# A second mixer in parts with y in two banks, and the attention's input prepared by pairs of tiles

## What was changed

Of half 1, the evacuation of `out`, the first product, the gelu and the second product are done in pairs of tiles (the first product of pair 1 goes to `bank[0][3]`). In both halves y lies in two banks, two tiles in each, and the statistics wait for y by pairs. `xh` is announced by pairs, turned into two banks, evacuated in two pieces and multiplied by pairs. GpSimd computes the power for y of half 1 ahead of the one for x1 of half 0, and one of six `keep_warm` matmuls behind the second mixer is left out.

```diff
+        def pair_cols(pair):
+            return slice(2 * P * pair, 2 * P * pair + 2 * P)
+        def y_bank(n):
+            return bank[n // HALF][n % HALF // 2][:, cols(n)]
+        def ln_bank(q, pair):
+            return bank[q][1 - pair][:, pair_cols(pair)]
+        def z_bank(q, pair):
+            return bank[q][3] if q == 0 or pair == 0 else bank[0][3]
...
             rstd_xh(0)
+            rstd_y(1)
             rstd_x1(0)
-            rstd_y(1)
             rstd_xh(1)
...
             def stats_y(q):
-                dve.wait_ge(y_ps, q + 1)
-                stats(lambda n: bank[q][0][:, cols(n)], 0, q, varA)
+                for n in tiles(q):
+                    dve.wait_ge(y_ps, n // 2 + 1)
+                    last = v.bn_stats(st[:, 0, n, :], y_bank(n))
+                link(last)
+                finish_stats(0, q, varA)
...
             def evac_out(q):
                 act.wait_ge(out_ps, q + 1)
-                a.activation(outT[:, q, :], bank[q][2], ACT.Identity, bias=bo).then_inc(outT_done, 1)
+                for c in ([slice(0, HT)] if q == 0 else [pair_cols(0), pair_cols(1)]):
+                    a.activation(outT[:, q, c], bank[q][2][:, c], ACT.Identity, bias=bo).then_inc(outT_done, 1)
                 a.activation(outT2[:, q, :], bank[q][2], ACT.Identity, bias=bo2).then_inc(outT_done, 1)
...
             def gelu_mixer(q):
...
+                for pair in range(2):
+                    act.wait_ge(z_ps, 2 + pair)
+                    a.activation(gT[:, 1, pair_cols(pair)], z_bank(1, pair)[:, pair_cols(pair)], ACT.Gelu, bias=vec("w1b")).then_inc(gT_done, 1)
...
             def evac_ln(q):
-                act.wait_ge(xhT_ps, q + 1)
-                a.activation(lnT[:, q, :], bank[q][1], ACT.Identity, bias=vec("l1b"), scale=vec("l1w")).then_inc(lnT_done, 1)
+                for pair in range(2):
+                    act.wait_ge(xhT_ps, 2 * q + pair + 1)
+                    a.activation(lnT[:, q, pair_cols(pair)], ln_bank(q, pair), ACT.Identity, bias=vec("l1b"), scale=vec("l1w")).then_inc(lnT_done, 1)
...
                 for n in tiles(q):
                     last = normalise(xh[:, q, cols(n)], z[:, n, :], 1, 2, n)
-                last.then_inc(xh_done, 1)
+                    if n % 2:
+                        last.then_inc(xh_done, 1)
...
             def mlp_in(q):
...
+                for pair in range(2):
+                    pe.wait_ge(outT_done, 3 + pair)
+                    t.matmul(z_bank(1, pair)[:, pair_cols(pair)], mixw[:, 2, :], outT[:, 1, pair_cols(pair)], start=True, stop=True).then_inc(z_ps, 1)
...
             def mlp_out(q):
-                pe.wait_ge(gT_done, q + 1)
-                for n in tiles(q):
-                    last = t.matmul(bank[q][0][:, cols(n)], gT[:, q, cols(n)], mixw[:, 3, :], start=False, stop=(n == HALF * q + HALF - 1))
-                last.then_inc(y_ps, 1)
+                for n in tiles(q):
+                    pe.wait_ge(gT_done, 2 + n % HALF // 2 if q else 1)
+                    last = t.matmul(y_bank(n), gT[:, q, cols(n)], mixw[:, 3, :], start=False, stop=(n % 2 == 1))
+                    if n % 2:
+                        last.then_inc(y_ps, 1)
...
             def transpose_xh(q):
-                pe.wait_ge(xh_done, q + 1)
-                transposes(bank[q][1], xh, q).then_inc(xhT_ps, 1)
+                for n in tiles(q):
+                    pair = n % HALF // 2
+                    pe.wait_ge(xh_done, 2 * q + pair + 1)
+                    last = t.transpose(ln_bank(q, pair)[:, P * (n % 2):P * (n % 2) + P], xh[:, q, cols(n)], idn)
+                    if n % 2:
+                        last.then_inc(xhT_ps, 1)
...
             def project_qkv(q):
-                pe.wait_ge(lnT_done, q + 1)
                 pe.wait_ge(att_loaded, 16)
                 for m in range(2):
+                    pe.wait_ge(lnT_done, 2 * q + m + 1)
...
-            keep_warm(bank[0][3], 6)
+            keep_warm(bank[0][3], 5)
             transpose_xh(0)
```

More of the change, by code:

```diff
@@ L583, in centre_y @@
                 for n in tiles(q):
-                    last = v.scalar_tensor_tensor(z[:, n, :], bank[q][0][:, cols(n)], moments[:, 0, n, 0:1], mixw[:, 4, :], ALU.subtract, ALU.mult)
+                    last = v.scalar_tensor_tensor(z[:, n, :], y_bank(n), moments[:, 0, n, 0:1], mixw[:, 4, :], ALU.subtract, ALU.mult)
                 last.then_inc(centred, 1)
@@ L830, in evac_out @@
                 act.wait_ge(out_ps, q + 1)
-                a.activation(outT[:, q, :], bank[q][2], ACT.Identity, bias=bo).then_inc(outT_done, 1)
+                for c in ([slice(0, HT)] if q == 0 else [pair_cols(0), pair_cols(1)]):
+                    a.activation(outT[:, q, c], bank[q][2][:, c], ACT.Identity, bias=bo).then_inc(outT_done, 1)
                 a.activation(outT2[:, q, :], bank[q][2], ACT.Identity, bias=bo2).then_inc(outT_done, 1)
             def gelu_mixer(q):
-                act.wait_ge(z_ps, q + 1)
-                a.activation(gT[:, q, :], bank[q][3], ACT.Gelu, bias=vec("w1b")).then_inc(gT_done, 1)
+                if q == 0:
+                    act.wait_ge(z_ps, 1)
+                    a.activation(gT[:, 0, :], bank[0][3], ACT.Gelu, bias=vec("w1b")).then_inc(gT_done, 1)
+                    return
+                for pair in range(2):
+                    act.wait_ge(z_ps, 2 + pair)
+                    a.activation(gT[:, 1, pair_cols(pair)], z_bank(1, pair)[:, pair_cols(pair)], ACT.Gelu, bias=vec("w1b")).then_inc(gT_done, 1)
             def evac_ln(q):
-                act.wait_ge(xhT_ps, q + 1)
-                a.activation(lnT[:, q, :], bank[q][1], ACT.Identity, bias=vec("l1b"), scale=vec("l1w")).then_inc(lnT_done, 1)
+                for pair in range(2):
+                    act.wait_ge(xhT_ps, 2 * q + pair + 1)
+                    a.activation(lnT[:, q, pair_cols(pair)], ln_bank(q, pair), ACT.Identity, bias=vec("l1b"), scale=vec("l1w")).then_inc(lnT_done, 1)
             def evac_qkv(q):
@@ L1043, in mlp_in @@
             def mlp_in(q):
-                pe.wait_ge(outT_done, 2 * q + 1)
                 pe.wait_ge(rot_done, 2 - q)
-                t.matmul(bank[q][3], mixw[:, 2, :], outT[:, q, :], start=True, stop=True).then_inc(z_ps, 1)
+                if q == 0:
+                    pe.wait_ge(outT_done, 1)
+                    t.matmul(bank[0][3], mixw[:, 2, :], outT[:, 0, :], start=True, stop=True).then_inc(z_ps, 1)
+                    return
+                for pair in range(2):
+                    pe.wait_ge(outT_done, 3 + pair)
+                    t.matmul(z_bank(1, pair)[:, pair_cols(pair)], mixw[:, 2, :], outT[:, 1, pair_cols(pair)], start=True, stop=True).then_inc(z_ps, 1)
             def mlp_skip(q):
-                pe.wait_ge(outT_done, 2 * q + 2)
+                pe.wait_ge(outT_done, 5 if q else 2)
                 pe.wait_ge(entered, q + 1)
                 for n in tiles(q):
-                    t.matmul(bank[q][0][:, cols(n)], outT2[:, q, cols(n)], idn, start=(n == HALF * q), stop=False)
+                    t.matmul(y_bank(n), outT2[:, q, cols(n)], idn, start=(n % 2 == 0), stop=False)
             def mlp_out(q):
-                pe.wait_ge(gT_done, q + 1)
                 for n in tiles(q):
-                    last = t.matmul(bank[q][0][:, cols(n)], gT[:, q, cols(n)], mixw[:, 3, :], start=False, stop=(n == HALF * q + HALF - 1))
-                last.then_inc(y_ps, 1)
+                    pe.wait_ge(gT_done, 2 + n % HALF // 2 if q else 1)
+                    last = t.matmul(y_bank(n), gT[:, q, cols(n)], mixw[:, 3, :], start=False, stop=(n % 2 == 1))
+                    if n % 2:
+                        last.then_inc(y_ps, 1)
             def transposes(bk, src, q):
```

## What the kernel has to compute

```python
# sequence mixer, out: [tokens, 128]
y = gelu_erf(out @ w1_w + w1_b)
y = y @ w2_w + w2_b + out
y = layernorm(y) * ln_g + ln_b
x = layernorm(x + y)
# attention over the sequences, mixture of experts
ln1 = layernorm(x) * ln1_weight + ln1_bias
q, k, v = split(ln1 @ qkv_weight.T)           # 16 heads of 8, 4 KV heads
probs = softmax(where(causal, q @ k.T / sqrt(8), min))
h = x + (probs @ v) @ proj_weight.T
ln2 = layernorm(h) * ln2_weight + ln2_bias
out = layernorm(x + h + moe(ln2))             # 8 experts, top 2
```

## The kernel as it stood

| what | value |
| --- | --- |
| time, median | 144.76 us |
| the profiled execution: its time, and its span on the slowest core (core 3) | 144.55 us, 142.6 us |
| busy share of the span: TensorE (PE), VectorE (DVE), ScalarE (ACT), GpSimd (POOL) | 87%, 73%, 45%, 36% |
| TensorE busy from 58.4 to 62.0 us on core 3 | 2.73 of 3.6 us |
| second mixer's gelu, ScalarE, 128x512 | 54.46 us, for 0.69 us |
| an evacuation of 128x512, and two of 128x256 one behind the other (ScalarE) | 0.69 us, 0.66 us |
| first experts' first product on TensorE | 80.11 us |

### Its profile

The page is one execution under the profiler, slowest core; times in us unless marked ns, Lnnn a source line. Parts: engine busy times, 40 slices in busy tenths (PEclk is TensorE's granted clock), DMA queues, the critical chain, the costliest instruction groups (busy, mean ns, idle before and its releaser), DMA issues. The chain is left out here.

```text
span 142.6 us, 2045 instructions; the slowest of 8 cores (141.0 to 142.6 us)
## 1 busy us (share of the span) xinstructions
PE 123.8 (87%) x646; PEld 90.5 (63%) x646; DVE 103.5 (73%) x356; ACT 64.8 (45%) x141; POOL 51.5 (36%) x58
## 2 busy tenths in 40 slices
PE   0099999999999979596989999999999999999910
PEld 0044544444444728394779799999787999999900
DVE  2899999089989996998999989934178981014492
ACT  4004212840002228577654776646973466664300
POOL 7000007930000024454996069933810073330032
PEclk9999999999999999999999999999999999999995
DMA  4979999700000000000000000000000011000002
GB/s 61 249 273 335 301 316 337 299 14 5 0 0 0 0 0 2 0 0 0 5 2 0 0 0 5 0 0 0 2 0 7 0 37 37 0 5 0 0 0 74
DMA packets 4186, 8.43 MB, mean 59 GB/s; under 512 B 464, under 2 KB 1616, under 8 KB 3920
## 3 DMA queue, kind: packets, MB, share of 16 engines
q1 hardware_dynamic: 4176, 8.31, 18.6%
HBM read 7.78 MB, written 0.52 MB: 58 GB/s over the span
## 5 line engine op out<-in xcount | busy, mean ns | idle before, releaser
L1167 PEld LDWEIGHTS rest<-ew,xprev 128*128 128x128 f32 x240 | 28.9, 192 | 1.7 <-issue 0.7
L1167 PE MATMUL rest<-ew,xprev 128*128 128x128 f32 x240 | 29.3, 275 | 0.3 <-ACT post L917 0.3
L1023 PE MATMUL sums<-xprev,tableT 128*128 128x512 f32 x56 | 25.1, 594 | 0.0
L926 ACT ACTIVATE xprev<-sums,hidden_bias 128x512 f32<-128x512 f32 x30 | 20.0, 700 | 8.6 <-PE sums L1149 8.6
L717 DVE SCALAR_TENSOR_TENSOR z<-rest,gates,z 128x128 f32<-128x128 f32 x28 | 8.0, 343 | 17.2 <-PE rest L1167 13.9
L314 POOL TENSOR_TENSOR rs<-var_eps,minus_half 128x4 f32<-128x4 f32 x8 | 8.1, 1012 | 28.7 <-DVE var_eps L565 28.7
L1023 PEld LDWEIGHTS sums<-xprev,tableT 128*128 128x128 f32 x56 | 10.2, 190 | 10.6 <-issue 10.5
L342 POOL TENSOR_TENSOR z<-z,post 128x512 f32<-128x512 f32 x8 | 10.2, 1272 | 9.8 <-ACT post L917 9.5
L1147 PE MATMUL sums<-l_high,ew_low 128*128 128x512 f32 x30 | 13.1, 438 | 0.0
L1005 PE MATMUL rest<-xT,win 128*128 128x512 f32 x8 | 6.6, 1007 | 7.2 <-DMA xT<-xT_dram 7.2
L1149 PE MATMUL sums<-l_high,ew_high 128*128 128x512 f32 x30 | 11.8, 394 | 0.0
(11 more groups left out here) (208 smaller groups left out, 243.7 us busy)
## 6 DMA issues: line engine op xcount, KB each, us to landing
xprev<-xprev_dram SPq DMA_DIRECT2D x14, 256.0 KB, 8.8
ew<-ew_dram SPq DMA_DIRECT2D x2, 1024.0 KB, 15.3
xT<-xT_dram SPq DMA_DIRECT2D x2, 256.0 KB, 5.7
x_in<-x_dram SPq DMA_DIRECT2D x1, 512.0 KB, 9.7
mixw<-mixw_dram SPq DMA_DIRECT2D x1, 384.0 KB, 8.7
out<-z SPq DMA_DIRECT2D x3, 128.0 KB, 1.8
win<-win_dram SPq DMA_DIRECT2D x1, 192.0 KB, 7.3
attw<-attw_dram SPq DMA_DIRECT2D x1, 164.0 KB, 11.6
```

Source lines behind the costliest of these rows:

```text
L926: a.activation(hT[:, q, e % 2, f, :], h_bank(q, e, f), ACT.Gelu_apprx_tanh, bias=hidden_bias[:, m:m + 1]).then_inc(hT_done, 1)
L1023: last = t.matmul(bank[q][part], tableT[:, j, part, :], xprev[:, q, j, :], start=(j == 0), stop=(j == NCH - 1))
L1167: last = t.matmul(moe_bank(q, e, n)[:, cols(n)], hT[:, q, e % 2, f, cols(n)], ew2[:, e, f, :], start=(f == 0), stop=(f == NF - 1))
```

## Forecast, written ahead of the run

No engine is full; two paths meeting at the attention's start bound the change. VectorE's, the later after the change, ends 0.45 us earlier, so 144.76 - 0.45 = 144.3 us, between 143.3 and 145.0 us; within 2%: 0.94.

## Measured

Faster: a run takes 0.58% less time than it did.

| | before | after |
| --- | --- | --- |
| time, median | 144.76 us | 144.16 us |
| profiled execution: time, span, slowest core | 144.55 us, 142.6 us, core 3 | 144.16 us, 142.3 us, core 2 |
| busy share: TensorE, VectorE, ScalarE, GpSimd | 87%, 73%, 45%, 36% | 87%, 73%, 46%, 36% |

The ratio of the times is 0.9942, with a 95% interval of 0.9914 to 0.997: the kernel is faster by 0.4 to 1.2 us. In some executions cores of one die stand at a lower clock and take several per cent longer; such executions are left out of the ratios, and such cores out of the readings unless all eight are named.

What follows compares the result with a forecast made beforehand.

Steps and rivals of the forecast that it cites:

- two paths end at the first scores: Start of attention: VectorE's last variance (61.89 us) and ScalarE's last q and k (61.95 us) meet; the later move counts.
- "About 1.0 us" from the first half's path: First half, transposes to q and k: working by pairs overlaps normalising, saving about 1.0 us, to about 60.9 us.
- "0.45 us" from VectorE's path: Second half's statistics: only 0.45 of 0.89 us stays behind the last product, so the path ends at 61.44 us.
- "about 0.5 us earlier": First attention scores: start about 0.5 us earlier, set by the later of the two paths, 61.44 us.
- "The end should move by nearly as much": After the scores, all waits on VectorE, GpSimd behind it or TensorE's experts: 144.76 - 0.45 = 144.3 us.
- The end of 0.45 us: Kernel's end: claimed to come 0.45 us earlier, at 144.3 us, for scores about 0.5 us earlier.
- The earlier power for y on GpSimd: Second half's statistics: the earlier power keeps it from waiting behind another power; no size given.
- A dip of the clock that reaches the experts: TensorE's experts: other pauses could bring a dip; 3 us at half clock would add 1.5 us, giving 145.8 us.

## Afterwards

### Why the prediction was right, and where two of its steps missed

The forecast was 144.3 us and the time 144.16 us. All points are counted from ScalarE's first evacuation of the first mixer's output, on each core.

**The cause: two paths end at the first scores, and the change shortens both.** VectorE's statistics of the second half ended 16.61 us after that mark and ScalarE's last q and k of the first half at 16.67 us; after the change they end at 15.99 and 15.67 us, the first score product starts at 15.90 us instead of 16.70 us, and 0.45 us of these 0.80 us reach the end of the attention's sums and the experts. That both paths were needed is shown by doing one alone: with the mixer's part alone the attention's sums ended at 25.62 to 25.66 us, with the pairs of the attention's input alone at 25.81 to 25.83 us (ratio 1.0012, 0.998 to 1.0045), against 25.64 to 25.68 us on seven cores before. With both they end at 25.18 to 25.21 us. This step of the prediction was right.

**"About 1.0 us" from the first half's path, by preparing the attention's input in pairs: right.** It measured 16.67 - 15.67 = 1.00 us. The forecast gave this figure without adding it up. With the pairs alone and all six `keep_warm` matmuls q and k were ready at 15.66 to 15.68 us as well, so the matmul that was left out has no share in it.

**"0.45 us" from VectorE's path, with the statistics waiting for y by pairs, so scores "about 0.5 us earlier": too small.** The path lost 0.62 us. About 0.4 us of that is the statistics of the first pair running under the products of the second, as forecast: they ended 0.92 us behind the last product before and 0.53 us behind it after. Some 0.2 us more came from the mixer in parts, whose last product ended 10.86 us after the mark instead of 11.08 us. And the scores gained 0.80 us, since they had stood 0.18 us behind what VectorE alone would have allowed: with only ScalarE's path shortened they started at 16.52 us.

**"The end should move by nearly as much": missed a term of 0.35 us.** Of 0.80 us only 0.45 us reached the attention's sums. The forecast left out that the order of two starts would turn round. Before, GpSimd's power for the second half started 0.01 to 0.03 us ahead of VectorE's first score product on seven of eight cores, and took 1.01 us. Now that product no longer waits for q and k and starts 0.17 us ahead of the power; the power takes 1.25 us, GpSimd's own score products start only 0.37 us earlier, and VectorE idles 0.30 us for the second of them.

The term shows up alone in two places. With only the pairs of the attention's input the scores came 0.18 us earlier and the sums 0.17 us later, which is again 0.35 us. And in the kernel before, on the one core where power and product started within 0.01 us of each other, the power took 1.43 us and the sums ended at 26.01 us, 0.35 us behind the other seven; that core gained the whole 0.80 us. Started with the product, 0.02 us or 0.17 us behind it, the power ended 1.41 to 1.43 us after the product's start; where it started 0.01 us or more ahead it took 1.01 us. Moving GpSimd's score products ahead of the power did not help: next to them VectorE's operations grew, and the sums ended at 25.65 to 25.76 us.

The Trainium skill, page "SBUF — State Buffer", section "SBUF: two separate sides", says that VectorE, when an operation of it reads two inputs from SBUF, and a GpSimd operation that reads SBUF hold a shared pair of ports one at a time, and that the one that starts first keeps it for its whole instruction. The traces agree with that in part only. VectorE's product did hold the power up. But on the seven cores where the power started first, VectorE's product took 0.58 to 0.60 us instead of 0.55 or 0.56 us and did not wait out the power's 1.01 us; here the measurement decides. That the ports are the reason was not shown by a run.

**The end of 0.45 us was met by luck.** The scores gained 0.30 us more than forecast (0.80 us instead of 0.5 us), and behind them 0.35 us were lost where 0.05 us had been allowed, which is 0.30 us the other way.

**The earlier power for y on GpSimd: right, and worth nearly as much as the whole.** With the old order of GpSimd's powers and the rest of the change the sums ended at 25.59 to 25.64 us, 0.4 us later than with the new order.

**A dip of the clock that reaches the experts, as the way to a slower kernel: it did not come so.** The granted clock stood at 1.00 again before the experts. It does fall ahead of them, from 62 to 71 us of the span, on four of eight cores before and two of eight after, and costs such a core 0.9 to 1.0 us, as the transposes of the attention queue behind slower matmuls (0.99 us after the sums instead of 0.06 us). With four matmuls put into TensorE's pause of some 1.3 us ahead of the second projection it fell on none of eight cores, in one profile; but with the mixer's part alone it fell on none of six either, with nothing in that pause. What brings the fall is open.

**What stays open.** A core with full clock gains 0.45 us, the one late core 0.80 us; the measured gain is 0.4 to 1.2 us. The time is that of the slowest of eight cores, the mark lies anywhere from 43.65 to 45.28 us in the two profiles, and the clock falls on some of them; whether the part above 0.45 us is more than this chance was not settled.

### What to carry to other kernels

Where two chains end in one instruction, each shortened alone can be worth nothing: read both ends before the join, and price the pair. An engine that gets free earlier may start ahead of a neighbour that it used to follow, so list what else begins within a few tenths of a microsecond of the new start. For programs on several cores compare stretches from a common mark on each core, since the spans of the slowest cores mix late starts and clock into the difference.

### What the runs showed of the hardware that was not expected

A GpSimd power of 128x4 values takes 1.01 us when it starts 0.01 to 0.03 us ahead of a VectorE product of two SBUF tensors, and the product then takes 0.58 to 0.60 us instead of 0.55 or 0.56 us. When it starts with the product or up to 0.17 us behind it, the power takes 1.25 to 1.43 us and ends 1.41 to 1.43 us after the product's start. So some 0.01 us between two starts decided over 0.4 us of GpSimd's time, and in the kernel before one of eight cores fell on the other side. Next to GpSimd's score products VectorE pays too: a 0.16 us variance took 0.46 us, and a 0.55 us product 1.10 us. And with the same program, in the same execution, the granted clock from 67 to 71 us, behind a pause of 1.28 or 1.29 us on TensorE, was 0.64 on core 2 and 1.00 on core 3.
